# First stage of a four-layer kernel: turn of the maximum in the next batch's first slot, low halves before the last maxima, later stream, reordered head

### What does this kernel compute?

```python
# layer 0
scale = cond @ norm_w.T + 1.0
h = x * (scale[:, None, :] * lax.rsqrt(mean(x * x, axis=-1, keepdims=True) + EPS))
u = h @ up_w.T                              # 512 -> 2 x 2048
val, gate = split(u, 2, axis=-1)
h = val * gelu(gate, approximate=False)
hq = clip(round(h * 127 / max|h|), -128, 127) / (127 / max|h|)      # a maximum for each position
wq = clip(round(down_w / mean|down_w|), -1, 1) * mean|down_w|       # ternary weights
x = hq @ wq.T + x
# layer 1: bottleneck adapter, its weights made for each batch from cond ("hyper")
# layer 2: layer norm with a conditioned bias; layer 3: attention and a gated FFN
```

### What was edited?

- Head: cond and the first of the eight condition weights are loaded first, the other seven behind x and the first up piece, the constants behind four up pieces. TensorE makes the first condition product (4 matmuls), the sums of squares, then the other 56 matmuls. VectorE and ScalarE prepare batch 0 first and the conditioned constants of later layers afterwards.
- Batch 0: the sums of absolute values come ahead of `normalise(1)`, which moves to slot 14, and TensorE's sum over partitions stands in the middle of slot 15.
- Boundaries: `turn(b)` moves from the end of batch b to the middle of slot 0 of batch b+1 (for the last batch it stays behind it), and VectorE's `low_parts(b + 1)` goes ahead of the last `track_max`.
- Stream: chunks go to 97 slots, from slot 5 of batch 1 to slot 11 of batch 7, none in slot 15 of a batch; before, to 108 slots in a row from slot 0 of batch 1.

```diff
@@ -55,7 +55,7 @@
 SPLITS = 32
 SPLIT_FIRST = NB * HY_CHUNKS
 CHUNKS = SPLIT_FIRST + SPLITS
-CHUNK_SLOTS = 6 * NJ + 12
+CHUNK_SLOTS = [b * NJ + j for b in range(1, NB) for j in range(NJ - 1)][5:-3]
 HY_BANK = S // (2 * NB)
 HY_HALF = HY_PER_BATCH // 2
 assert HY_CHUNKS == NJ == UP_HALVES
@@ -72,11 +72,15 @@
 
 def chunks_in(b, j):
 
-    t = (b - 1) * NJ + j
-    if t < 0:
+    if b * NJ + j not in CHUNK_SLOTS:
         return range(0)
-    first, end = (min(CHUNKS, -(-CHUNKS * x // CHUNK_SLOTS)) for x in (t, t + 1))
+    t = CHUNK_SLOTS.index(b * NJ + j)
+    first, end = (-(-CHUNKS * x // len(CHUNK_SLOTS)) for x in (t, t + 1))
     return range(first, end)
+
+
+def batch_chunks(b):
+    return [g for j in range(NJ) for g in chunks_in(b, j)]
 
 
 def slot_before(b, j, back):
@@ -237,12 +242,10 @@
 
             @block.sync
             def _(sp):
-                sp.dma_start(condw, dram["cond_w"]).then_inc(condw_in, 16)
-                sp.dma_start(cond[:], dram["cond"]).then_inc(condw_in, 16)
+                sp.dma_start(cond[:], dram["cond"]).then_inc(cond_in, 16)
+                sp.dma_start(condw[:, 0, :], dram["cond_w"][:, 0, :]).then_inc(cond_in, 16)
                 sp.dma_start(x_next[:], dram["x"][0]).then_inc(x_next_in, 16)
-                for dst, src in ((t["ident"][:], "ident"), (t["pvec"][:], "pvec"), (t["bd"][:], "bd"),
-                                 (t["base"][:], "base_w"), (base_b, "base_b")):
-                    sp.dma_start(dst, dram[src]).then_inc(const_in, 16)
+
                 def half_piece(name, n):
                     return dram[name][n // 2, :, (n % 2) * HALF:(n % 2 + 1) * HALF]
 
@@ -253,6 +256,12 @@
                     sp.dma_start(ring[:, n % RING, :],
                                  half_piece("up", n) if n < UP_HALVES else half_piece("down", n - UP_HALVES + SIDE))\
                         .then_inc(ring_in[n % RING], 16)
+                    if n == 0:
+                        sp.dma_start(condw[:, 1:8, :], dram["cond_w"][:, 1:8, :]).then_inc(condw_in, 16)
+                    if n == RING - 1:
+                        for dst, src in ((t["ident"][:], "ident"), (t["pvec"][:], "pvec"), (t["bd"][:], "bd"),
+                                         (t["base"][:], "base_w"), (base_b, "base_b")):
+                            sp.dma_start(dst, dram[src]).then_inc(const_in, 16)
                     if n in range(6, 6 + SIDE):
                         sp.dma_start(side[n - 6], half_piece("down", n - 6)).then_inc(side_in, 16)
                     if n == UP_HALVES - 1:
@@ -316,9 +325,8 @@
                     if not last:
                         sp.wait_ge(h0_ready, C * b + C)
                         sp.dma_start(x_next[:], dram["x"][b + 1]).then_inc(x_next_in, 16)
-                    first, end = chunks_in(b, 0)[0], chunks_in(b, NJ - 1).stop
-                    for g in range(first + RING, end + RING):
-                        stream(g)
+                    for g in batch_chunks(b):
+                        stream(g + RING)
 
                 for n in range(8):
                     for lin, src in (("out_lin", dram["out_w"][n // 2, :, (n % 2) * HALF:(n % 2 + 1) * HALF]),
@@ -357,12 +365,12 @@
             @block.tensor
             def _(pe):
 
-                pe.wait_ge(condw_in, 32)
-                for i in range(8):
-                    for c in range(C):
-                        last = nc.tensor.matmul(ps_hy[:, 0, (C * i + c) * NB:(C * i + c + 1) * NB],
-                                                condw[:, i, c * P:(c + 1) * P], cond[:], start=True, stop=True)
-                last.then_inc(cond_done, 1)
+                def condition(first, end):
+                    for i in range(first, end):
+                        for c in range(C):
+                            last = nc.tensor.matmul(ps_hy[:, int(i == 0), (C * i + c) * NB:(C * i + c + 1) * NB],
+                                                    condw[:, i, c * P:(c + 1) * P], cond[:], start=True, stop=True)
+                    last.then_inc(cond_done, 1)
 
                 def sum_squares(n):
                     pe.wait_ge(sumsq_ready, n + 1)
@@ -385,7 +393,9 @@
                 def spread(p):
 
                     pe.wait_ge(max_col_ready, p + 1)
-                    if not (isinstance(p, int) and p == 0):
+                    if p == 0:
+                        pe.wait_ge(wstep, 2)
+                    else:
                         pe.wait_ge(y_part, C * p)
                     for bank, col in ((ps_d, inv_col), (ps_sq, max_col)):
                         for k in range(4):
@@ -407,8 +417,10 @@
                                               start=(j == 0), stop=(j == NJ - 1))
                     mm.then_inc(down_done, 1)
 
-                def turn(b):
-
+                def turn(b, last):
+
+                    if not last:
+                        pe.wait_ge(sqrt_done, b + 2)
                     pe.wait_ge(max_step, MAX_STEPS * b + MAX_STEPS)
                     for k in range(4):
                         mm = nc.tensor.transpose(ps_sq[:, k * P:(k + 1) * P], run_max[:, k * P:(k + 1) * P],
@@ -434,6 +446,12 @@
                                 nc.tensor.matmul(bank, hi, h0_hi[:, c, :], start=(c == 0), stop=False)
                                 nc.tensor.matmul(bank, hi, h0_lo[:, c, :], start=False, stop=False)
                                 mm = nc.tensor.matmul(bank, lo, h0_hi[:, c, :], start=False, stop=(c == C - 1))
+                            if not first and j == 0 and part == 0:
+                                turn(b - 1, False)
+                            if first and j == NJ - 1 and part == 0:
+                                pe.wait_ge(wstep, 1)
+                                nc.tensor.matmul(ps_d[:, 0:1], t["ones"][:], abs_tot[:], start=True, stop=True)\
+                                    .then_inc(wsum, 1)
                         mm.then_inc(up_done, 1)
                         if not first:
                             if j == 0:
@@ -445,27 +463,23 @@
                                 down(b - 1, DOWN_SLOTS.index(j))
                         if j == 13 and not last:
                             sum_squares(b + 1)
-                        if first and j == 14:
-
-                            pe.wait_ge(wstep, 1)
-                            nc.tensor.matmul(ps_d[:, 0:1], t["ones"][:], abs_tot[:], start=True, stop=True)\
-                                .then_inc(wsum, 1)
                     if not first:
                         down(b - 1, C - 1)
-                    if not last:
-                        pe.wait_ge(sqrt_done, b + 2)
-                    turn(b)
-
+
+                pe.wait_ge(cond_in, 32)
+                condition(0, 1)
                 pe.wait_ge(consts_set, 5)
                 sum_squares(0)
-                pe.wait_ge(cond_out, 1)
+                pe.wait_ge(condw_in, 16)
+                condition(1, 8)
+                batch(0, False)
+                pe.wait_ge(cond_out, 2)
                 pe.wait_ge(const_in, 80)
                 pe.wait_ge(cond_split, 3)
-                batch(0, False)
-                pe.wait_ge(wstep, 2)
                 for b in range(1, NB):
                     batch(b, b == NB - 1)
 
+                turn(NB - 1, True)
                 spread(NB - 1)
                 pe.wait_ge(h_done, NJ * NB)
                 for j in range(NJ):
@@ -534,24 +548,27 @@
                     nc.scalar.activation(y_max[:], ps_sq[:], ACT.Copy).then_inc(y_max_ready, 1)
 
                 act.wait_ge(consts_set, 5)
-                act.wait_ge(condw_in, 32)
+                act.wait_ge(cond_in, 32)
                 nc.scalar.activation(cond_hl[:, 0:NB], cond[:], ACT.Copy, scale=HC_SCALE).then_inc(cond_split, 1)
                 nc.scalar.activation(cond_h0[:, 0:NB], cond[:], ACT.Copy, scale=HC_SCALE).then_inc(cond_split, 1)
                 squares(0)
                 act.wait_ge(cond_done, 1)
-                nc.scalar.activation(t["cn"][:].rearrange("p i c b -> p (i c b)"), ps_hy[:, 0, 0:8 * C * NB],
+                nc.scalar.activation(t["cn"][:, CN_NORM].rearrange("p c b -> p (c b)"), ps_hy[:, 1, 0:C * NB],
                                      ACT.Copy).then_inc(cond_out, 1)
-
-                act.wait_ge(cond_out, 1)
-                act.wait_ge(const_in, 80)
-                for c in range(C):
-                    nc.scalar.activation(t["tar"][:, c, :], t["cn"][:, CN_LIN, c, :], ACT.Tanh,
-                                         bias=t["pvec"][:, PV_LINB, c:c + 1]).then_inc(cond_out, 1)
                 root(0)
                 piece(0)
                 high_parts(0)
                 for n in range(1, AHEAD):
                     piece(n)
+                act.wait_ge(cond_done, 2)
+                nc.scalar.activation(t["cn"][:, CN_LIN:].rearrange("p i c b -> p (i c b)"),
+                                     ps_hy[:, 0, C * NB:8 * C * NB], ACT.Copy).then_inc(cond_out, 1)
+
+                act.wait_ge(cond_out, 2)
```

(29 more changed lines are left out.)

### What did one profiled run look like?

How to read it: one execution, slowest core, us unless ns; L and a number is a source line. 1 busy time by engine, 2 the same in 40 slices (tenths; PEclk the granted TensorE clock), 3 DMA queues, 4 the chain that set the end, 5 groups by cost and what they waited for, 6 DMA issues and landing times. The chain is left out here.

```text
span 3071.4 us, 46922 instructions
## 1 busy us (share of the span) xinstructions
PE 2772.3 (90%) x17938; PEld 1350.2 (44%) x17938; DVE 1903.5 (62%) x2575; ACT 1335.0 (43%) x1802; POOL 667.9 (22%) x323
## 2 busy tenths in 40 slices
PE   7779999999988366899999999999999999999989
PEld 4334444544443123444444444544544544444434
DVE  4657777787776245477467476566566556656542
ACT  3233333333331226546436536537626625726621
POOL 0300000000000106325215315305404504504400
PEclk9889999999999576799999999999999999999989
DMA  4544344444672240332442342252262262252222
GB/s 172 171 150 142 123 160 136 131 159 143 202 238 79 75 116 15 75 118 70 111 137 69 106 143 70 93 156 69 83 165 70 70 179 69 70 162 72 81 78 90
DMA packets 181474, 354.68 MB, mean 115 GB/s; under 512 B 46576, under 2 KB 104048, under 8 KB 174960
## 3 DMA queue, kind: packets, MB, share of 16 engines
q1 hardware_dynamic: 181232, 351.41, 37.0%
HBM read 280.05 MB, written 54.53 MB: 109 GB/s over the span
## 5 line engine op out<-in xcount | busy, mean ns | idle before, releaser
L1261 POOL TENSOR_TENSOR split_p<-prob,split_p 128x1024 f16<-128x1024 f32 x256 | 548.4, 2145 | 643.7 <-ACT split_p L1530 643.2
L1360 PE MATMUL ps_f<-f_hi,wring 128*128 128x512 f16 x2048 | 666.4, 382 | 16.7 <-DVE f_lo L1822 10.3
L1738 DVE TENSOR_REDUCE q_max<-ps_s 128x1 f32<-128x512 f32 x512 | 348.7, 685 | 114.1 <-PE ps_s L1368 112.4
L1521 ACT ACTIVATE prob<-ps_t 128x512 f32<-128x512 f32 x512 | 299.4, 592 | 266.1 <-PE ps_t L1384 236.1
L434 PE MATMUL ps_u<-h_hi,up_hi 128*128 128x512 f16 x1024 | 396.0, 387 | 11.7 <-DVE h_lo L618 10.5
L435 PE MATMUL ps_u<-h_lo,up_hi 128*128 128x512 f16 x1024 | 395.8, 386 | 0.0
L436 PE MATMUL ps_u<-h_hi,up_lo 128*128 128x512 f16 x1024 | 395.3, 386 | 0.0
L1360 PE MATMUL ps_f<-f_lo,wring 128*128 128x512 f16 x1024 | 390.6, 381 | 0.0
L1360 PEld LDWEIGHTS ps_f<-f_hi,wring 128*128 128x128 f16 x2048 | 200.2, 98 | 264.8 <-issue 26.0
L1360 PE MATMUL ps_f<-g_hi,wring 128*128 128x512 f16 x1024 | 311.3, 378 | 0.0
L564 ACT ACTIVATE gelu<-ps_u 128x512 f32<-128x512 f32 x128 | 76.3, 596 | 532.4 <-PE ps_u L436 532.3
(11 more groups left out here) (210 smaller groups left out, 4398.2 us busy)
## 6 DMA issues: line engine op xcount, KB each, us to landing
ring<-in_hyper SPq DMA_DIRECT2D x128, 512.0 KB, 4.2
wring<-split_gh SPq DMA_DIRECT2D x128, 512.0 KB, 3.3
wring<-split_attn SPq DMA_DIRECT2D x64, 512.0 KB, 4.3
wring<-split_out SPq DMA_DIRECT2D x64, 512.0 KB, 3.8
qs<-split_p SPq DMA_DIRECT2D x96, 128.0 KB, 4.4
ks<-split_p SPq DMA_DIRECT2D x96, 128.0 KB, 5.2
x_next<-in_x SPq DMA_DIRECT2D x8, 1024.0 KB, 7.3
ring<-in_up SPq DMA_DIRECT2D x16, 512.0 KB, 3.8
```

What stands on the lines that cost most here:

```text
L1261: nc.gpsimd.tensor_tensor(p_lo[:, h % 2, two, :], prob[:, two, :], p_hi[:, h % 2, two, :], ALU.subtract).then_inc(p_lo_done, 1)
L1360: mm = nc.tensor.matmul(ps_f[:, bank, :], lo if term == 2 else hi, r_lo if term == 1 else r_hi, start=(q == 0), stop=(q == count - 1))
L1521: nc.scalar.activation(prob[:, kb, :], ps, ACT.Exp, scale=SCORE_SCALE)\
L1738: nc.vector.tensor_reduce(q_max[:, gp % 2, qb, r:r + 1], ps, AX.X, ALU.max)\
```

### How fast was the old version?

| what | value |
|---|---|
| median of 3 runs | 3074.08 us (3072.4 to 3076.61) |
| profiled execution: time / span | 3073.4 us / 3071.4 us |
| TensorE busy over the span | 2772.3 us (90%) |
| first stage, 0 to 1000 us: TensorE / VectorE / ScalarE busy | 896.0 / 705.4 / 321.4 us |
| 117 to 142 us (end of batch 0): TensorE busy | 5.39 + 2.78 us of 25 |
| 165 to 225 us (batch 1): TensorE busy | 45.55 us of 60, granted clock 0.84 |
| first up product of batch 0 starts at | 35.14 us |
| GpSimd busy, 117 to 165 us (8 ternary pieces) | 4.25 + 11.00 + 14.77 us |
| TensorE's waits, 110 to 220 us | 22.6 us for hyw_lo, 9.2 for abs_tot, 8.2 for run_max |
| its wait for run_max at the end of batch 7 | 35.2 - 8.2 - 25.0 (220 to 960 us, six waits) = 2.0 us |
| DMA, 690 to 810 us / 810 to 930 us | 160 / 230 GB/s, busy share 0.48 / 0.73 |

### What was predicted before the run?

TensorE was taken to bound the first stage, with only its waits to be won. The terms 9 + 23 + 20 - 2 made 50 us, so 3024 us, between 3006 and 3047.

### What happened to the run time?

Run time went down by 1.7%.

| | before | changed |
|---|---|---|
| median | 3073.24 us (3070.48 to 3076.61, 4 runs) | 3019.33 us (3015.89 to 3022.8, 4 runs) |
| profiled execution: time / span | 3073.4 / 3071.4 us | 3018.7 / 3016.7 us |
| end of layer 0 (first load of the next layers issued) | 1004.12 us | 947.29 us |

The ratio to the kernel before is 0.9825, 95% interval 0.9809 to 0.984: 53.9 us faster. Layer 0 ends 56.8 us earlier; the later layers, which are the same code, took 2067.3 us before and 2069.4 after, and between 2065.1 and 2071.0 us in all profiles of this study. So the end of layer 0 is the sharper measure, and what follows goes by it.

What follows compares the result with a forecast made beforehand.

Steps and rivals of the forecast that it cites:

- Head: Before batch 0: the first up product waits 10.5 us; batch 0 would begin near 26 us instead of 35.1, gaining 9 us.
- Behind batch 0: After batch 0: 40 us of waits for abs_tot, maximum and first chunks, less 17 us of new wait, gaining 23 us.
- Other boundaries: Remaining turns between batches, which waited 27 us: earlier low halves and a hidden turn keep 3.3 us each, 20 in all.
- the denser stream: Split chunks in batches 6 and 7, whose stage moved 230 GB/s already: a charge of 2 us.
- Slower after all: Weight stream runs dry, losing 0.6 us in each of its 97 slots: 58 us back, 3082 us; chance 0.02.

### Why was the prediction right, and where its parts were not?

The forecast was 3024 us, between 3006 and 3047; measured were 3019.3, 53.9 us faster where 50 were forecast. The main cause is the new slots of the weight stream, above all its late start: put alone into the old kernel, the new slots (from slot 5 of batch 1 on, none in slot 15 of a batch) ended layer 0 39.9 us earlier, of 56.8 us for the whole change, and took out all 22.6 us that TensorE had waited for chunks in batch 1. Of the 32.9 us by which layer 0 ended later with the old slots put back into the changed kernel, the late start alone, with chunks in slot 15 as well, won back 24.4 (980.15 to 955.77 us); keeping slot 15 free brought the other 8.5, of which 1.1 was there at the first gelu already and so is scatter.

A slot is one of the 16 steps of a batch. A chunk is a piece of the streamed weights, whose products TensorE makes ahead of its next slot. The low halves (h_lo) are the part of a batch's input that VectorE makes last and that its first up products wait for. A boundary runs from slot 15 of a batch to slot 0 of the next. Stretches are measured between the starts of ScalarE's gelu, of which each slot has one.

**Head (forecast 9 us).** It was said that only the first of the condition products stay ahead of the sums of squares, that the others (7/8 of 13.82 us) run while VectorE normalises, and that batch 0 begins near 26 us. (The trace records each of the 32 f32 products twice: what stays ahead is 4 products, 8 of its 64 rows, not the 4 of 64 that the forecast wrote, and 28 products follow, not 56; its 7/8 was right.) It began at 25.24 us, as the last of these products ended, 9.9 us earlier than before, and the first gelu came 11.2 us earlier. The 1.3 us between the two cannot be laid to the change: six of the first up products came 0.43 us apart where twelve had, and that number varies with the same head (12, 6 and 9 in three kernels with the old one, 6 to 10 in five with the new). With the old head alone put back, every slot up to batch 6 was 9.7 to 9.9 us late and layer 0 ended 9.2 us later, so next to nothing behind it took the gain up.

**Behind batch 0, slot 14 to slot 7 of batch 1 (forecast 23 us, measured 33.6).** The forecast took 40 us of waits away and charged 17 for a new one, since the scale that GpSimd's ternary pieces wait for comes no sooner and two of these pieces stand ahead of the low halves in VectorE's list. That was right almost to the number: 16.0 us for the low halves and 0.5 for abs_tot, the sum of absolute values. Moving the absolute sums forward therefore brought little: with the old order there the 9.2 us wait for that sum came back, the 16.0 shrank to 6.2, and layer 0 ended 1.4 us later. What was mis-sized was the late start, booked at its 22.6 us of waits. The new slots alone shortened this stretch by 29.9 us. Seven chunks fewer are multiplied in it (about 0.41 us each by the trace, 2.9 us, paid later), and up products ran faster: 34 of the 216 in this stretch followed one another at 0.42 us before, 23 with the new slots alone and 7 after the whole change, nearly all others at 0.216, in step with the granted clock (0.80 and 0.83 before, 1.00 at the end of it after). TensorE idled less ahead of them; 11 slow products fewer are 2.2 us, 27 fewer 5.5. The waits (40.0 - 16.5 = 23.5 us), the chunks and the faster products make 31.9 of the 33.6 us; where the rest comes from stays open.

Why the early chunks cost so much: each engine works in the order of its list, and the lists of TensorE, SyncE, VectorE and ScalarE closed a loop. TensorE had the chunk's products ahead of its next slot; the chunk waited for its load; the loads waited for the ternary weights, whose sources lay in the same buffers, the later ones in SyncE's list behind a wait for all of them; VectorE's ternary pieces, which ScalarE then finishes, stood behind an h that only TensorE's next slot could give. With the old slots put back into the changed kernel, 21.6 us of these waits returned and layer 0 ended 32.9 us later. The Trainium skill, "PSUM — Partial Sum Buffer", section "Engine vs sequencer instructions", states that the queues of ScalarE, VectorE and GpSimd are strict first in, first out; the trace agrees: in that run GpSimd's part of the last two ternary pieces was done by 148.3 us, and VectorE's part ran only behind the h ahead of it, at 164.2 us.

**Other boundaries (forecast 20 us, less 2 for the denser stream; measured 12.0 net).** This is the step that failed, in its cause and in its return. The forecast laid the gain to the low halves coming two VectorE operations earlier and to the turn hiding behind half a slot. With that old order put back alone the six boundaries took 77.7 us instead of 73.5: 4.2 us. The chunks of slot 15, which the forecast did not name, were the larger part: with the new slots alone, in the old order, the boundaries fell from 98.1 to 77.1 us. The two share one gain, because both shorten the same piece of VectorE's list between the last h and the low halves: with the old slots put back and the new order kept they took 89.2, so the order was worth 98.1 - 89.2 = 8.9 us there. The return was mis-sized as well: the insides of batches 2 to 7 grew by 12.3 us, not 2. 2.9 of these are the seven chunks moved out of batch 1. TensorE's short waits outside the start of batch 1, for chunks (from 3.4 to 8.4 us) and for h (from 1.2 to 4.4), grew by 8.2 together. With the late start but chunks in slot 15 too (103 slots instead of 97) the insides took 594.7 for 601.1 us, but the boundaries 86.8 for 73.5.

**Slower after all (chance 0.02).** The denser stream would have had to lose 0.6 us in each of its 97 slots, 58 us in all; the insides of the batches grew by 12.3 us.

That the sum came out so near is in part luck, since misses partly cancelled: the forecast had 10.6 us too little behind batch 0 and 2.2 at the head, but 6 too much at the other boundaries, and the unchanged later layers happened to be 2.1 us longer.

### What carries over to other kernels?

Before side work is spread evenly over the slots of a pipeline, look at what its first pieces wait for: started a few slots later, it can cost little, where an early piece at the head of an in-order list holds up the very work that would release it. Keep side work out of the slot ahead of a hand-over between stages, since what matters there is the length of one engine's list between two products. Where several moves shorten the same list their gains do not add up; put each back alone, and read the loss at marks in the trace rather than from the median of a run whose other parts scatter.

### What did the runs show of the hardware?

In the changed kernel the four low halves took 3.33 us at 126.49 us, while GpSimd worked on the ternary pieces, and 2.49 us at 462.40 us, where it was idle. The difference lies in one of the four: three took 0.68 us as at the other place, the last 1.52. In the kernel before, too, one of the four took 1.61 us there, and the GpSimd piece that ran beside it took 4.27 us where the other seven took 3.70 to 3.71. The Trainium skill, "SBUF — State Buffer", section "Who interferes with whom", says that a VectorE instruction with two SBUF inputs contends with a GpSimd instruction that reads SBUF. The lengthened one fits that; the three others, which took no longer though GpSimd was busy beside them too, do not show it, and no run here took GpSimd away at that place.

Behind the wait of 4.08 us at the end of batch 3 the kernel before was granted 0.65 of the clock, between the two levels of 1.2 and 2.4 GHz on the mean, for 4.9 us; the changed kernel kept 1.00 at the same place. The columns are those of the stretches above; before:

```profile
517.10:522.00 4.90, 4.89 (x17) 2.05 (x18) 4.57 (x9) 0.00 (x0) 0.00 (x0) 0.65 0.10 40
522.00:527.00 5.00, 5.00 (x55) 3.65 (x54) 0.44 (x1) 1.04 (x2) 0.00 (x0) 1.00 0.44 174
```

and after:

```profile
463.00:468.00 5.00, 4.39 (x22) 2.17 (x23) 4.93 (x9) 0.00 (x0) 0.00 (x0) 1.00 0.00 0
```

At the very start the clock's column is no help. In the changed kernel the first up products follow the condition products without a pause and still come 0.43 us apart until 27.75 us, 0.216 after 28 us, as at the lower level; the record says 1.00 for that stretch too (and for 35 to 40.2 us of the kernel before, with 12 such products). Why they are slow there stays open.
